# Reordering attention steps 10 to 55 on TensorE, with other first loads and a split last batch, in a cross-attention and adapter kernel

### What is the reference?

```python
h = layernorm(x)
q = rmsnorm(h, ln_w) @ w_q.T            # 512 -> 32 heads x 128
k, v = ctx @ w_k.T, ctx @ w_v.T
score = softmax(where(mask, q @ k.T + position_bias, -inf))   # per batch and head, 128 x 128
x = x + h + (score @ v) @ w_out.T       # back to 512
h = layernorm(x)
result = h @ W.T + b
w = softmax((h @ Wq.T * h @ Wk.T).sum(32) / sqrt(32))         # 8 experts
x = x + h + result + adapters(h @ A.T, w) @ Bm               # rank 16 each
```

### Which lines change?

- The first loads: weights of both plain units and context tiles now come interleaved, four groups, the first context tile in two halves of the tokens. `first_passes` now works on both units for each tile. There are 7 warm-up matmuls for 9. The loads of the two later context quarters still follow them.
- Steps 10 to 55 (`NEAR <= s < NB * (G - 2)`): PV and scores stand ahead of the first Q product, where before it stood ahead of them.
- In step 5 DVE computes `at_low(1)` at the start of the step and not in its middle.
- Around the first Q unit, the splits of its last operands (`x_high`, `x_low`) stand ahead of `sum_high`, `sum_low`.
- Last batch: its matmuls are made in two halves of 256 columns, in two PSUM banks; the adapters of batch 6 and the transpose of batch 7's adapter input move from behind the W matmuls into their middle; each half of the result is added once its own half is finished, and batch 6's result is added ahead of `u_low(7)`.

```diff
@@ -66,7 +66,7 @@
...
-WARM = 9
+WARM = 7
...
                     sp.wait_ge(bm_ready, NB * (g - 1))
...
-            for columns, quarter, loaded in ((0, CB11, b0_in), (1, CB21, b1_in)):
-                for k in range(2):
-                    i = 2 * columns + k
-                    sp.dma_start(first_raw[:, i], wk_plain[0].rearrange("p (i a n) -> p i a n", i=4, a=2)[:, i]).then_inc(
-                        k0_in[i], 16)
-                    sp.dma_start(c_quarter[:, quarter, k, :], ctx_t[0, columns, :, k, :]).then_inc(loaded[k], 16)
-            for k in range(2):
-                sp.dma_start(second_raw[:, k], wk_plain[1].rearrange("p (k a n) -> p k a n", k=2, a=4)[:, k]).then_inc(
-                    k1_in[k], 16)
+            def load_plain(n, i, loaded):
+                sp.dma_start(plain_raw[n][:, i], wk_plain[n].rearrange("p (i a n) -> p i a n", i=4, a=2)[:, i]).then_inc(
+                    loaded, 16)
+
+            load_plain(0, 0, first_in)
+            for half in range(2):
+                ts = slice(TOK // 2 * half, TOK // 2 * (half + 1))
+                sp.dma_start(c_quarter[:, CB11, 0, ts], ctx_t[0, 0, :, 0, ts]).then_inc(tokens_in[half], 16)
+            load_plain(1, 0, k1_in[0])
+            for i in range(1, 4):
+                load_plain(0, i, tiles_in[i - 1])
+                sp.dma_start(c_quarter[:, (CB11, CB21)[i // 2], i % 2, :], ctx_t[0, i // 2, :, i % 2, :]).then_inc(
+                    tiles_in[i - 1], 16)
+                load_plain(1, i, k1_in[i])
             sp.dma_start(c_quarter[:, CB12], ctx_t[1, 0]).then_inc(c_in[CB12], 16)
             sp.dma_start(c_quarter[:, CB22], ctx_t[1, 1]).then_inc(c_in[CB22], 16)
             load_kraw(2)
...
@@ -682,19 +691,23 @@
             def plain_high(i):
+
                 columns, k = i // 2, i % 2
-                act.wait_ge(k0_in[i], 16)
-                copy(kw_hi[:, 0, BY_COLUMNS[columns], k, :], first_raw[:, i]).then_inc(k0_hi, 1)
-                if columns == 0:
-                    act.wait_ge(b0_in[k], 16)
-                    copy(c_hi[:, B11, k, :], c_quarter[:, CB11, k, :]).then_inc(b0_hi, 1)
-                else:
-                    act.wait_ge(b1_in[k], 16)
-                    copy(c_hi[:, B21, k, :], c_quarter[:, CB21, k, :]).then_inc(b1_hi, 1)
-
-            def second_high(k):
-                act.wait_ge(k1_in[k], 16)
-                copy(kw_hi[:, 1, 0:4, k, :], second_raw[:, k]).then_inc(k1_hi, 1)
+                t, quarter = ((B11, CB11), (B21, CB21))[columns]
+                if i == 0:
+                    act.wait_ge(first_in, 16)
+                else:
+                    act.wait_ge(tiles_in[i - 1], 32)
+                copy(kw_hi[:, 0, BY_COLUMNS[columns], k, :], plain_raw[0][:, i]).then_inc(k0_hi, 1)
+                if i == 0:
+                    for half in range(2):
+                        ts = slice(TOK // 2 * half, TOK // 2 * (half + 1))
+                        act.wait_ge(tokens_in[half], 16)
+                        copy(c_hi[:, t, k, ts], c_quarter[:, quarter, k, ts]).then_inc(b_hi, 1)
+                else:
+                    copy(c_hi[:, t, k, :], c_quarter[:, quarter, k, :]).then_inc(b_hi, 1)
+                act.wait_ge(k1_in[i], 16)
+                copy(kw_hi[:, 1, BY_COLUMNS[columns], k, :], plain_raw[1][:, i]).then_inc(k1_hi, 1)
             def plain_copy(n, cell):
                 act.wait_ge(plain_done, PLAIN_CELLS.index((n, cell)) + 1)
...
@@ -791,11 +801,15 @@
                 c21_copy(n)
                 if n + 2 in PREPARED and n < Q0:
                     raw_high(PREPARED[n + 2])
+                    if n == Q0 - 1:
+                        for k in x_steps(n):
+                            x_high(k)
                     sum_high(PREPARED[n + 2])
                 if n < Q0:
                     u2_copy(n + 1)
-                for k in x_steps(n):
-                    x_high(k)
+                if n < Q0 - 1:
+                    for k in x_steps(n):
+                        x_high(k)
             def at_high(s):
...
@@ -1066,6 +1073,8 @@
             sum_low(3)
             for n in range(PLAIN, Q0 + 1):
                 c22_sum(n)
+                if n == Q0:
+                    sum_low(PREPARED[n + 1])
                 if n in (30, 31):
                     for k in x_steps(n - 1):
...
@@ -1152,6 +1162,9 @@
                 n = Q0 + 1 + g
                 if j == 0 and g > 0:
                     c12_sum(n - 1)
+                if s == NB + 1:
+
+                    at_low(1)
                 if j == 1 and n < UNITS:
                     c11_sum(n)
...
@@ -1178,8 +1191,9 @@
                     dve.wait_ge(hidden_done, B)
                 if s == CATCH_UP:
                     add_output(s - LAG - 3)
-                for v in pv_of(s)[-1:]:
-                    at_low(v)
+                if s != NB + 1:
+                    for v in pv_of(s)[-1:]:
+                        at_low(v)
                 if g == G - 1 and j >= 2:
                     wo_low(g, slice(j - 2, j - 1))
...
@@ -1226,9 +1240,10 @@
                     sub(squares[0], turned_y(b), squares[1]).then_inc(yt_lo, 1)
             def result(b, part=0, columns=slice(0, D)):
-                dve.wait_ge(fo_done, b + 1)
+                dve.wait_ge(fo_done, b + part + 1)
                 dve.wait_ge(resid_b_done, b + 1)
-                nc.vector.tensor_tensor(resid[:, b, columns], ps_w[b % 2][:, columns], resid_b[b % 2][:, columns],
+                made = ps_end[part] if b == B - 1 else ps_w[b % 2]
+                nc.vector.tensor_tensor(resid[:, b, columns], made[:, columns], resid_b[b % 2][:, columns],
                                         ALU.add).then_inc(result_done, 1)
...
@@ -1300,12 +1315,12 @@
                     op0=ALU.mult, op1=ALU.mult).then_inc(u_done, 1)
                 if b == 0:
                     add_output(BLOCKS - 1)
+                if b > 0:
+                    result(b - 1)
                 if b == B - 1:
                     u_low(b)
-                if b > 0:
-                    result(b - 1)
             for part in range(2):
-                result(B - 1, part, slice(D // 2 * part, D // 2 * (part + 1)))
+                result(B - 1, part, HALVES[part])
         @block.tensor
...
@@ -1368,23 +1383,33 @@
                 pe.matmul(o, al, bh, start=False, stop=False)
                 return pe.matmul(o, ah, bl, start=False, stop=(k == 1 and h == 1))
-            def first_passes(k, h):
-
-                high, low, t = ((b0_hi, b0_lo, B11), (b1_hi, b1_lo, B21))[k]
+            def first_passes(n, k, h):
+
+                i, t = 2 * k + h, (B11, B21)[k]
                 bh, bl = c_hi[:, t, h, :], c_lo[:, t, h, :]
-                rows = [(plain_bank(0, r)[:, :], kw_hi[:, 0, ((0, 3), (1, 2))[k][r], h, :],
-                         kw_lo[:, 0, ((0, 3), (1, 2))[k][r], h, :]) for r in range(2)]
-                pe.wait_ge(k0_hi, 2 * k + h + 1)
-                pe.wait_ge(high, h + 1)
+                high, low = ((k0_hi, k0_lo), (k1_hi, k1_lo))[n]
+                rows = [(plain_bank(n, r), kw_hi[:, n, ((0, 3), (1, 2))[k][r], h, :],
+                         kw_lo[:, n, ((0, 3), (1, 2))[k][r], h, :]) for r in range(2)]
+                pe.wait_ge(high, i + 1)
+                if n == 0 and i == 0:
+                    for half in range(2):
+                        ts = slice(TOK // 2 * half, TOK // 2 * (half + 1))
+                        pe.wait_ge(b_hi, half + 1)
+                        for o, ah, al in rows:
+                            pe.matmul(o[:, ts], ah, bh[:, ts], start=(half == 0), stop=False, skip_group_check=True)
+                else:
+                    if n == 0:
+                        pe.wait_ge(b_hi, i + 2)
+                    for o, ah, al in rows:
+                        pe.matmul(o[:, :], ah, bh, start=(i == 0), stop=False, skip_group_check=True)
+                pe.wait_ge(low, i + 1)
                 for o, ah, al in rows:
-                    pe.matmul(o, ah, bh, start=(k == 0 and h == 0), stop=False, skip_group_check=True)
-                pe.wait_ge(k0_lo, 2 * k + h + 1)
+                    pe.matmul(o[:, :], al, bh, start=False, stop=False, skip_group_check=True)
+                if n == 0:
+                    pe.wait_ge(b_lo, i + 1)
                 for o, ah, al in rows:
-                    pe.matmul(o, al, bh, start=False, stop=False, skip_group_check=True)
-                pe.wait_ge(low, h + 1)
-                for o, ah, al in rows:
-                    m = pe.matmul(o, ah, bl, start=False, stop=(k == 1 and h == 1), skip_group_check=True)
-                    if k == 1 and h == 1:
+                    m = pe.matmul(o[:, :], ah, bl, start=False, stop=(i == 3), skip_group_check=True)
+                    if i == 3:
                         m.then_inc(plain_done, 1)
...
@@ -1417,12 +1442,8 @@
                 pe.matmul(ps[7][:, 0:P], part_u3[:, 0:P], part_u3[:, 0:P], start=True, stop=True)
             for k in range(2):
```

(83 more changed lines are left out.)

### What did one profiled run look like?

The page is one execution under the profiler, slowest core; times in us unless marked ns, Lnnn a source line. Parts: engine busy times, 40 slices in busy tenths (PEclk is TensorE's granted clock), DMA queues, the critical chain, the costliest instruction groups (busy, mean ns, idle before and its releaser), DMA issues.

```text
span 822.7 us, 12662 instructions
## 1 busy us (share of the span) xinstructions
PE 816.4 (99%) x4182; PEld 696.2 (85%) x4182; DVE 581.1 (71%) x986; ACT 387.8 (47%) x954; POOL 263.4 (32%) x239
## 2 busy tenths in 40 slices
PE   8999999999999999999999999999999999999998
PEld 7888888888888888888888888888888888888997
DVE  6865835854857687886677667766776777678964
ACT  5743532542453356655445544554455444473221
POOL 0000000000000002984555555555555555351321
PEclk9999999999999999999999999999999999999999
DMA  8546547748986447785666676567665756760341
GB/s 312 180 136 214 165 164 218 205 151 198 207 265 190 146 162 244 207 253 183 210 203 184 185 215 202 164 198 217 190 180 187 212 169 184 241 202 10 94 116 64
DMA packets 129344, 152.77 MB, mean 186 GB/s; under 512 B 13440, under 2 KB 82944, under 8 KB 129024
## 3 DMA queue, kind: packets, MB, share of 16 engines
q1 hardware_dynamic: 129280, 151.97, 60.8%
HBM read 98.96 MB, written 52.96 MB: 185 GB/s over the span
## 4 chain that ended last, share of the span: by engine, by line
PE 95%; DVE 1%; ACT 1%; issue 1%; DMA 1%; SPq 0%; DVEq 0%; ACTq 0%
PE ps L1358 17%; PE ps L1360 17%; PE ps L1359 17%; PE ps L1499 7%; PE ps L1501 7%; PE ps L1500 7%; PE ps L1469 7%; PE ps L1411 6%; PE ps L1554 1%; PE ps L1553 1%; PE ps L1552 1%; PE ps L1598 1%; PE ps L1597 1%; PE ps L1596 1%; ACT probs L816 1%
## 5 line engine op out<-in xcount | busy, mean ns | idle before, releaser
L665 ACT ACTIVATE part<-ps 128x512 f32<-128x512 f32 x138 | 82.4, 597 | 256.5 <-PE ps L1360 256.5
L571 POOL TENSOR_TENSOR probs<-probs,row_scale 128x512 f32<-128x512 f32 x64 | 68.4, 1069 | 178.9 <-DVE row_scale L1190 178.5
L571 POOL TENSOR_TENSOR bias_mask<-room,mask_neg 128x512 f32<-128x512 f32 x64 | 75.1, 1174 | 123.2 <-DMA room<-bias 123.2
L816 ACT ACTIVATE probs<-probs,neg_max 128x128 f32<-128x128 f32 x256 | 99.7, 391 | 7.4 <-DVE neg_max L1169 7.2
L1499 PE MATMUL ps<-wo_hi,at_hi 128*128 128x512 f32 x256 | 102.6, 401 | 0.5 <-DVE at_lo L902 0.5
L1501 PE MATMUL ps<-wo_hi,at_lo 128*128 128x512 f32 x256 | 100.3, 392 | 0.0
L1500 PE MATMUL ps<-wo_lo,at_hi 128*128 128x512 f32 x256 | 99.7, 390 | 0.0
L1127 DVE TENSOR_TENSOR resid<-ps,resid 128x512 f32<-128x512 f32 x128 | 84.8, 684 | 16.2 <-PE ps L1501 16.0
L1358 PE MATMUL ps<-wide_hi,kw_hi 128*128 128x512 f32 x224 | 92.4, 413 | 0.0
L1166 DVE TENSOR_TENSOR probs<-ps,bias_mask 128x512 f32<-128x512 f32 x64 | 44.1, 689 | 65.8 <-PE ps L1411 65.8
L1360 PE MATMUL ps<-wide_hi,kw_lo 128*128 128x512 f32 x224 | 87.8, 392 | 0.0
(11 more groups left out here) (137 smaller groups left out, 1705.2 us busy)
## 6 DMA issues: line engine op xcount, KB each, us to landing
turn_room<-blocks_t SPq DMA_DIRECT2D x264, 64.0 KB, 1.8
probs_t<-turn_room SPq DMA_DIRECT2D x66, 256.0 KB, 3.9
k_room<-stage SPq DMA_DIRECT2D x64, 256.0 KB, 2.2
v_room<-stage SPq DMA_DIRECT2D x64, 256.0 KB, 2.6
room<-k_room SPq DMA_DIRECT2D x64, 256.0 KB, 2.9
room<-v_room SPq DMA_DIRECT2D x64, 256.0 KB, 3.8
kraw<-wqk SPq DMA_DIRECT2D x30, 512.0 KB, 4.7
room<-wv SPq DMA_DIRECT2D x16, 512.0 KB, 6.5
```

The costliest lines, as they stand in the source:

```text
L571: return nc.gpsimd.tensor_tensor(o, a, b, op)
L665: return nc.scalar.activation(o, i, ACT.Copy)
L816: e = nc.scalar.activation(probs[:, s % 2, i, :], probs[:, s % 2, i, :], ACT.Exp, bias=neg_max[:, s % 2, i:i + 1], accum_out=row_sum[:, s ...
```

### How fast was the old version?

| what | value |
|---|---|
| time, median of 3 | 823.69 us (823.39 to 823.75) |
| the profiled execution | 824.46 us, its span 822.7 us |
| PE (TensorE matmul) busy | 816.4 us, 99% |
| DVE busy | 581.1 us, 71%; 17.6 of the 20 us from 20 to 40 us |
| ACT busy | 387.8 us, 47% |
| POOL (GpSimd) busy | 263.4 us, 32% |
| granted TensorE clock | 1.00 in every slice |
| warm-up matmuls | 1.05 to 4.68 us; the first real matmul begins at 4.87 us |
| pace of 512-column matmuls when fed | one in 0.23 us |
| two neighbouring attention steps | scores begin at 504.52 and at 511.79 us |
| loads of `probs_t`, issue to landing | 2.5 least, 3.9 median, 7.1 us longest |

### Faster or slower?

Change in run time: +0.33%.

The changed kernel takes 826.49 us (median of 8 executions, 825.36 to 826.99), the kernel before 823.46 us (8 executions, 823.00 to 824.13). The ratio is 1.0033, with a 95% interval of 1.0024 to 1.0041: slower by 3 us. The profiled execution after took 826.83 us, with a span of 825.0 us, 2.3 us more than the span before; that one execution of before stood 1 us above its median, so the traces show less of a difference than the medians do.

A forecast was written before the change was run, and what follows sets the result against it. TensorE, busy for 99% of the span, was taken as the bound. Gains 0.9 + 0.5 + 0.4 - 0.1 = 1.7 us take 823.7 to 822.0 us, and 0.2 us of hidden stalls to 821.8, range 820.2 to 823.2.

The forecast's parts named there:

- 0.1 us lost: Steps 10 to 55: PV comes about 2.2 us earlier against its load; short stalls of 0 to 0.3 us, counted as 0.1.
- no wait there to remove: Steps 10 to 55: same matmuls, one plain fp32 block per step as before, and no TensorE wait that the change could remove.
- The slower case: Most of 46 steps: PV, now first, waits 0.08 us each for late probs_t loads; 3.7 us back, 825.5 us; slower: chance 0.05.
- The front: First tiles and first 24 real matmuls: TensorE could be some 2.3 us ahead but keeps about 1 us, counted as 0.9.
- DVE's fixed queue: Front: DVE's unchanged work from 13.92 to 34.63 us, ending in a weight split, which TensorE meets after gaining 0.97 us.
- Step 5: Step 5: at_low moves ahead, so TensorE's one wait for at_lo goes, 0.5 us gained.
- The end: Last batch: three additions, 1.45 us in a row behind the adapters; batch 6's earlier and staggered halves gain about 0.4 us.
- hidden short stalls: Short stalls hidden between overlapping rows may go as well, taken as another 0.2 us gained.

### Why was the prediction wrong?

The prediction was 821.8 us, in a range of 820.2 to 823.2 us, from 0.9 us gained in front, 0.5 us in step 5, 0.4 us at the end, 0.2 us of short stalls and 0.1 us lost in steps 10 to 55. The kernel takes 826.49 us, 3.0 us more than before (ratio 1.0033, 1.0024 to 1.0041).

**The main cause is the new order of steps 10 to 55.** With the old order put back and all else kept, the kernel took 823.40 us against 823.60 for the kernel before. The new order alone in the kernel before took 825.28 us. In it PV, the product of the probabilities with V, is the first work of a step, and PV has one PSUM bank. DVE has to read that bank (the `at_lo` subtraction) before PV may write it again. In one step of four it does so only behind a sum of a Q block, which waits for ScalarE's copy of the first Q product, and the transpose of the probabilities; and the new order has put that product later and PV earlier. This is also the step that has no second Q product and is 1.36 us shorter, so only twelve output matmuls stand between the product and PV. TensorE is ready for PV 2.95 us after the product's last matmul starts, the chain behind that matmul is over after 2.99 us, and DVE is still reading when TensorE arrives. In the trace `at_lo` ended at 384.53 us, TensorE could have gone on at 384.49, and PV began at 384.69; in all twelve such steps PV began 0.14 to 0.16 us after `at_lo` had ended. Their intervals grew from 5.91 to 6.15 us, 2.9 us in all; the other steps gave about 0.9 us back. With `at_lo` put ahead of the transpose in the short steps these intervals fell to 5.88 us and the time to 824.36 us. With the scores ahead of PV, which delays PV by 0.9 us and changes nothing else, they were 5.91 us, and the time 823.81 us.

The bank is not the whole loss. The new order cost 1.7 us alone and 3.1 us with the other parts of the change. In the traces the difference is 0.54 and 0.73 us of late loads, told below, and 0.37 us ahead of the scores of step 10, whose cause stays open.

The Trainium skill, in "Perfetto Trace Analysis", section "Matmuls", says that independent matmul groups should rotate through different PSUM banks, so that one is emptied while the next is computed. The trace agrees for PV, which has a single bank and waited for it. "PSUM — Partial Sum Buffer" of the Trainium skill, section "Engine vs sequencer instructions", calls the queues of ScalarE and VectorE strict first-in first-out. The trace agrees: `at_lo`, whose high part ScalarE had made by 383.06 us, started at 383.88, as the transpose ahead of it ended.

**The step that failed: "no wait there to remove", and so 0.1 us lost.** The prediction asked of the moved PV only whether its operand, the load of `probs_t`, would be there. It didn't ask for its output bank. The trace of before held the warning: in such a step `at_lo` ended at 384.69 us and the last output matmul began at 384.72, so that a PV directly behind it, at 384.95 us, had 0.26 us to spare even with the Q product still in its old place. In the changed kernel PV began 0.16 us after `at_lo` had ended, which leaves 0.1 us, and the product moved back besides. Also, a list of waits is blind here, since matmul rows overlap by 0.16 us: the list of the changed kernel has none of the twelve waits for `at_lo`, where the starts show 2.9 us more. The one wait of 0.4 us for `at_lo` in it stands at 354.97 us, ahead of the reordered steps, and is there with the old order too.

**The slower case was named with the wrong mechanism.** The prediction's way to a slower time was PV waiting for late loads in most steps, 825.5 us. Loads did cost something: one PV began at 615.58 us as its load, issued at 611.68, landed 3.8 us later, and one at 716.86 us, as a load issued at 707.35 landed 9.4 us later. These are 0.54 and 0.73 us in that trace, not in most steps. Neither appears with the new order alone, which had 1.88 us from the bank and the pace alone. With the old order put back the same load, issued at 704.45 us, also took 8.8 us, landed at 713.25, and no wait came of it, by 0.3 us. With the new first loads alone in the kernel before, and so the old order, it took 9.3 us and PV began 0.33 us late. So this load isn't slow because of the new order; it took 8.2 to 9.4 us in the five traces with the new first loads and 7.1 to 7.6 us in the three with the old ones, for a reason that no run shows.

**The front: right in the trace, wrong in the time.** The prediction said that DVE's fixed queue, ending at 34.63 us, lets TensorE keep 0.9 us. The product that needs it started at 34.78 us for 35.60, 0.82 us earlier, waiting for that split:

```profile
34.78 0.47 PE L1373 MATMUL ps<-c_hi,kw_hi 128*128 128x512 f32 x1 [0.74 <-DVE kw_lo L916]
```

But the new front alone in the kernel before took 824.54 us against 823.95 (ratio 1.0008, 0.9999 to 1.0017). Three things are shown in the traces. The old front is not always as slow as in the one trace that the sum was made from: in another its queue started at 12.33 us and not at 13.92, and that product started at 34.45 us, earlier than with the new front. And TensorE, when early, meets a wait of 0.5 us at the first Q unit (16.8 us from the first Q product to the scores of step 1, for 15.9), which the changed order around that unit takes away. And that kernel has the late load of 0.33 us. How often each happens in the timed executions is open. But the profiled executions of the three kernels with the old front took 0.7 to 1.0 us more than the medians of their kernels, and those of the five with the new front from 0.1 less to 0.3 us more. That would fit an old front that is slower in those traces than in most executions, but no run shows it.

**Step 5: 0.5 us expected, 0.1 us kept.** With the `at_lo` of step 5 moved ahead the wait went: the interval after it is 5.94 us for 6.64. But the next interval grew from 7.29 to 7.90 us, where PV now waited 0.39 us for the next `at_lo`. It is the same miss in small: no second wait behind the first was looked for.

**The end: 0.4 us expected, 0.49 us found**, from the last attention step to the end 82.16 us for 82.65. With this, the step 5 and the first Q unit alone the kernel took 823.38 us against 823.95 (ratio 0.9993, 0.9984 to 1.0002), which agrees with it but isn't clear of noise.

The 0.2 us of hidden short stalls were a guess. In the steps without a stall the new order did take about 0.03 us less per step, 0.9 us in all; why is not shown. With the scores ahead of PV the steps had the old 7.27 us.

### What carries over to other kernels?

Before a block of matmuls is moved forward, look up each of its waits, and the one for its output bank as much as those for its operands: when does the last reader of that bank end in the shortest of the steps, and not in the usual one? Where that is within some tenths of a microsecond, move the reader first. Compare starts from step to step, not idle time, since overlapping rows hide stalls of 0.1 to 0.2 us, and twelve of 0.2 us decided this case. A wait of some kind in a list need not be the one that a theory is about: look up where it stands. And a gain read off the start of one trace, where loads arrive, may be a property of that execution.

### What did the runs show of the hardware?

A 256 KB load of `probs_t` took 2.3 us at the least, 3.8 in the median, and 9.4 at most in the same kernel. The long one stands behind the 1 MB and 512 KB weights of the last layer, issued 1.4 and 1.0 us ahead of it. At that place it took 7.1, 7.4 and 7.6 us in the three traces with the old front, and 8.2 to 9.4 us in the five with the new front, 650 us after the front; no run here says why.

A matmul that waited for DVE to finish reading its PSUM bank began 0.14 to 0.16 us after DVE's row had ended, in 24 cases of two traces.

The matmuls of 256 columns went at 0.12 us each, half of the 0.23 us of 512 columns, so that splitting the last batch in halves cost TensorE next to nothing:

```profile
821.57 0.28 PE L1570 MATMUL ps<-wide_lo,wide_hi 128*128 128x256 f32 x1
821.69 0.28 PE L1571 MATMUL ps<-wide_hi,wide_lo 128*128 128x256 f32 x1
821.81 0.28 PE L1569 MATMUL ps<-wide_hi 128*128 128x256 f32 x1
```
